# Second layer's weights split part by part on three engines, last stage's last step reordered

**Trace summary.** One profiled execution on the slowest core, in us unless ns is written; L12 is line 12 of the kernel. 1 busy time (PEld: TensorE's weight loads), 2 busy tenths in 40 slices (PEclk: granted clock), 3 DMA queues, 4 the chain that ended last, 5 costly groups with the idle time before them and its releaser, 6 DMA issues.

```text
span 1244.2 us, 29755 instructions
## 1 busy us (share of the span) xinstructions
PE 1176.8 (95%) x10914; PEld 989.1 (79%) x10914; DVE 908.0 (73%) x1771; ACT 818.7 (66%) x2459; POOL 551.7 (44%) x535
## 2 busy tenths in 40 slices
PE   4799999999999888899999999999999999999997
PEld 3577788887877677788888888888888888888675
DVE  4779989889897757876667667666767676666564
ACT  3588978989786747566665565566665655656443
POOL 3446556646462326533433433334333334344343
PEclk9999999999999999999999999999999999999999
DMA  3250000000000000000000000000000100000011
GB/s 106 95 222 19 14 14 18 13 13 8 14 11 6 1 19 9 2 10 1 2 10 1 2 10 1 2 10 1 11 1 2 57 1 1 2 1 2 18 50 37
DMA packets 18574, 25.38 MB, mean 20 GB/s; under 512 B 1424, under 2 KB 17040, under 8 KB 17936
## 3 DMA queue, kind: packets, MB, share of 16 engines
q1 hardware_dynamic: 18448, 23.69, 5.8%
HBM read 21.58 MB, written 2.10 MB: 19 GB/s over the span
## 4 chain that ended last, share of the span: by engine, by line
PE 57%; ACT 2%; DVE 2%; issue 1%; DMA 0%; SPq 0%; ACTq 0%
PE psum L1801 14%; PE psum L1853 9%; PE psum L1836 9%; PE psum L1820 8%; PE psum L1803 7%; PE psum L1863 3%; ACT prob L1957 2%; PE psum L1322 1%; PE psum L1386 1%; DVE wzl L2134 1%; PE psum L1336 1%; PE psum L1887 1%; PE psum L1872 1%; PE psum L1879 1%; PE psum L1364 1%
## 5 line engine op out<-in xcount | busy, mean ns | idle before, releaser
L1741 POOL TENSOR_TENSOR prob<-prob,l_z_inv 128x512 f32<-128x512 f32 x256 | 264.8, 1046 | 385.9 <-DVE l_z_inv L2057 385.8
L1957 ACT ACTIVATE prob<-psum,l_neg_max 128x256 f32<-128x256 f32 x512 | 238.9, 481 | 203.4 <-DVE l_neg_max L2050 203.4
L794 ACT ACTIVATE ring_e<-ring_e,neg_max 128x128 f32<-128x128 f32 x512 | 164.3, 406 | 15.1 <-DVE neg_max L973 15.0
L2050 DVE TENSOR_REDUCE l_neg_max<-psum 128x2 f32<-128x512 f32 x256 | 158.7, 683 | 11.2 <-PE psum L1820 11.1
L1836 PE MATMUL psum<-ident,prob 128*128 128x128 f32 x1024 | 134.5, 273 | 7.1 <-ACT prob L1957 7.1
L1836 PEld LDWEIGHTS psum<-ident,prob 128*128 128x128 f32 x1024 | 116.8, 141 | 19.3 <-issue 9.9
L478 POOL TENSOR_TENSOR ring_e<-ring_e,cross_add 128x512 f32<-128x512 f32 x64 | 85.1, 1347 | 91.8 <-DVE ring_e L968 91.8
L1853 PE MATMUL psum<-pT,vs 128*64 128x256 f32 x1024 | 124.6, 385 | 0.0
L478 POOL TENSOR_TENSOR ring_e<-ring_e,self_add 128x512 f32<-128x512 f32 x64 | 85.9, 1356 | 62.1 <-DVE ring_e L968 61.5
L1957 ACT ACTIVATION_READ_ACCUMULATOR prob<-psum,l_neg_max 128x1 f32 x512 | 108.1, 211 | 0.0
L2081 DVE SCALAR_TENSOR_TENSOR kl<-psum,kh 128x512 fp32r<-128x512 f32 x64 | 44.3, 692 | 87.3 <-ACT kh L1979 87.3
(11 more groups left out here) (208 smaller groups left out, 3217.1 us busy)
## 6 DMA issues: line engine op xcount, KB each, us to landing
wz_raw<-wz_in SPq DMA_DIRECT2D x2, 1536.0 KB, 14.7
wi_raw<-wi_in SPq DMA_DIRECT2D x2, 1536.0 KB, 20.5
x_in<-x SPq DMA_DIRECT2D x8, 256.0 KB, 2.8
cT<-ctxT SPq DMA_DIRECT2D x8, 256.0 KB, 2.9
w<-w_in SPq DMA_DIRECT2D x2, 1024.0 KB, 8.7
l_ub<-ctx_in SPq DMA_DIRECT2D x8, 256.0 KB, 2.8
cg<-ctx_in SPq DMA_DIRECT2D x4, 512.0 KB, 4.0
out<-fin SPq DMA_DIRECT2D x8, 256.0 KB, 2.1
```

The costliest lines, as they stand in the source:

```text
L794: last = nc.scalar.activation(e, e, ACT.Exp, bias=neg_max[:, n % RE, h:h + 1])
L1741: pool.tensor_tensor(e, e, z_inv[:, t % RE, h, :].unsqueeze(2).broadcast_to([P, 2, D]), ALU.mult)\
L1957: last = nc.scalar.activation(prob[:, t % RE, h, qt * D:(qt + 1) * D], score_bank[b][h][:, qt * D:(qt + 1) * D], ACT.Exp, bias=neg_max[:, ...
L2050: nc.vector.tensor_reduce(neg_max[:, t % RE, h, :], score_bank[b][h].rearrange("p (t c) -> p t c", t=2), AX.X, ALU.max, negate=True).then_ ...
```

**Timings so far.**

- time, median of 3 runs: 1245.84 us (1245.05 to 1247.12)
- profiled execution: 1245.98 us, its span 1244.2 us
- TensorE (PE) busy: 1176.8 us, 95%
- VectorE (DVE) busy: 908.0 us, 73%
- ScalarE (ACT) busy: 818.7 us, 66%
- GpSimd (POOL) busy: 551.7 us, 44%
- TensorE busy, 560 to 574 us (second round): 14.00 of 14 us
- last output instruction of VectorE: 1240.84 us, for 0.75 us

**Computes.**

```python
# L1, for each half s of the 256 columns, with its own weights
h = Wqkv_s @ z1ss[:, :, s] + Winj_s @ u1ss[:, :, s]        # [b, 3*16*64, 128] each
q, k, v = split(h)
prob = softmax((q + r_w_bias) . k * 64 ** -0.5)             # 16 heads, 256 x 256
x = Wo @ (prob . v) + bo + z1ss; layer norm over the 128 rows
# L2, two batches at a time in the kernel
x2 = v . softmax(q . k)^T + x1
# L3: no softmax, so theta.(phi.g) is formed as a small matrix first
out = gamma * inv_std * (W_w @ (g phi^T / 256)^T theta + w_b - mean) + beta + x2
```

**Patch.** In the first round ScalarE rounds only the two `wz` tensors of a part, VectorE rounds the two `wi` tensors, and GpSimd takes all four remainders. The parts are dealt to the steps by a table. VectorE's clearing of `y` moves ahead of the rounds. In the last step of the last stage the product with V goes to banks 0 and 1 (`psum[:, 0:2]`), the order on TensorE is changed, `hw` has two buffers, and the last output is computed and stored batch by batch.

```diff
-    hw = sb("hw", [P, P])
+    hw = sb("hw", [P, 2, P])
-    product = psum[:, 4:6, 0:D]
+    def product(n):
+        return psum[:, 4:6, 0:D] if n < HALVES - 1 else psum[:, 0:2, 0:D]
 ...
+        def store_last():
+            n = HALVES - 1
+            for b in range(2):
+                sp.wait_ge(out_made, n + 1 + b)
+                sp.dma_start(v["out"].rearrange("b p d -> p b d")[:, 2 * n + b, :], fin[:, n % 2, b, :])\
+                    .then_inc(last_written[b], 16)
 ...
         def last_maps(n):
             pe.wait_ge(*work.out(("h", n)))
             pe.wait_ge(*work.out(("t", n)))
+            if n > 0:
+                pe.wait_ge(out_made, n)
 ...
         def times_v(n):
             for b in range(2):
                 pe.wait_ge(copied[b], n + 1)
             if n == 0:
                 pe.wait_ge(*joins["product_free"])
-            else:
+            elif n < HALVES - 1:
                 pe.wait_ge(out_made, n)
 ...
         def step(n):          # TensorE
-            if n + 1 < HALVES:
-                scores(n + 1)
+            if n == HALVES - 1:
+                gram(n)
+                turn(n)
+                thetas(n - 1)
+                heads(n)
+                times_v(n)
+                last_maps(n - 1)
+                return
+            scores(n + 1)
 ...
         def step(n):          # VectorE
             more = n + 1 < HALVES
+            if not more:
+                turned_out(n)
+                add_x(n)
+                output(n - 1)
+                return
 ...
         def end():            # VectorE
-            output(HALVES - 1)
+            ...
+            for b in range(2):
+                nc.vector.scalar_tensor_tensor(out=fin[:, n % 2, b, :], in0=last_map[:, b, :], scalar=bn[:, 2:3],
+                                               in1=x2b[:, n % 2, b, :], op0=ALU.mult, op1=ALU.add)\
+                    .then_inc(out_made, 1)
 ...
+        IN_TURN = [(2, 3), (4,), (5,), (6,), (7, 8), (9,), (), ()]
 ...
         def rounded(name):
             n = "v" + name[1] if name[0] == "v" else "qk" + name[1]
-            return 2 * (PARTS.index(n) + 1) if n in PARTS else 0
+            if n not in PARTS:
+                return ()
+            k = PARTS.index(n) + 1
+            return ((z_lo_made, 2 * k), (i_lo_made, 2 * k)) if k <= AT_ONCE else ((lo_later, 4 * (k - AT_ONCE)),)
 ...
+            def rest_later(n):          # GpSimd
+                for m, (hi, lo, raw) in enumerate(tensors):
+                    pool.wait_ge((z_hi_later, i_hi_later)[m // 2], 2 * (n - AT_ONCE) + m % 2 + 1)
+                    pool.tensor_tensor(part(lo, n), part(raw, n), part(hi, n).bitcast(F32), ALU.subtract)\
+                        .then_inc(lo_later, 1)
             def body(i, first, last):
                 for n in range(PAIRS):
                     for b in range(NB):
                         for h in range(2):
                             norm(i, NB * n + b, h)
-                        t = NB * n + b
-                        if first and t < len(PARTS) - AT_ONCE:
-                            rest_part(t + AT_ONCE)
+                    if first:
+                        for m in IN_TURN[n]:
+                            rest_later(m)
 ...
+            def round_later(n):         # ScalarE
+                for hi, lo, raw in tensors[0:2]:
+                    nc.scalar.copy(part(hi, n), part(raw, n)).then_inc(z_hi_later, 1)
 ...
+            def round_later(n):         # VectorE
+                for hi, lo, raw in tensors[2:4]:
+                    nc.vector.tensor_copy(part(hi, n), part(raw, n)).then_inc(i_hi_later, 1)
 ...
                     if first:           # VectorE, at the end of step n
-                        for m in range(NB * n, NB * n + NB):
-                            if 0 < m <= len(PARTS) - AT_ONCE:
-                                rest_part(m - 1 + AT_ONCE)
-                    if n == T_Y:
-                        if first:
-                            nc.vector.memset(y[:, :, :], 0.0).then_inc(y_done.sem, 1)
-                        else:
-                            residual(i)
+                        for m in IN_TURN[n]:
+                            round_later(m)
+                    if n == T_Y and not first:
+                        residual(i)
 ...
+            nc.vector.memset(y[:, :, :], 0.0).then_inc(y_done.sem, 1)
             rounds(dve, body, tail)
```

More of the change, by code:

```diff
@@ L1195, in third_stage @@
     score_bank = [[psum[:, 2 * k + b, :] for b in range(2)] for k in range(2)]
-    product = psum[:, 4:6, 0:D]
+    def product(n):
+        return psum[:, 4:6, 0:D] if n < HALVES - 1 else psum[:, 0:2, 0:D]
     last_map = psum[:, 4:6, D:2 * D]
     def step_fills(n):
+        if n == HALVES - 1:
+            return [("g", n), ("t", n - 1), ("h", n)]
         names = [("t", n - 1)] if n > 0 else []
@@ L1225, in third_stage @@
     out_written = [sem(f"out{k}_written") for k in range(2)]
+    last_written = [sem(f"last{b}_written") for b in range(2)]
     def half(b):
@@ L1256, in sync @@
                 load(n // 2 + 2)
-            store(n)
-        for k in range(2):
-            sp.wait_ge(out_written[k], 16 * (HALVES // 2))
+            if n < HALVES - 1:
+                store(n)
+        store_last()
+        sp.wait_ge(out_written[0], 16 * (HALVES // 2))
+        sp.wait_ge(out_written[1], 16 * (HALVES // 2 - 1))
+        for b in range(2):
+            sp.wait_ge(last_written[b], 16)
     def gpsimd(pool):
@@ L1371, in last_maps @@
             pe.wait_ge(*work.out(("t", n)))
+            if n > 0:
+                pe.wait_ge(out_made, n)
             for b in range(2):
-                last = mm(last_map[:, b, :], hw[half(b), :], theta[half(b), :], start=True, stop=True)
+                last = mm(last_map[:, b, :], hw[half(b), n % 2, :], theta[half(b), :], start=True, stop=True)
             last.then_inc(maps_done, 1)
@@ L1385, in times_v @@
                 for kt in range(2):
-                    last = mm(product[:, b, :], vpg[:, n % 2, b, kt, 0:P], pT[:, b, kt * D:(kt + 1) * D],
+                    last = mm(product(n)[:, b, :], vpg[:, n % 2, b, kt, 0:P], pT[:, b, kt * D:(kt + 1) * D],
                               start=kt == 0, stop=kt == 1)
@@ L1462, in read_heads @@
             act.wait_ge(*work.full(("h", n)))
-            if n > 0:
-                act.wait_ge(maps_done, n)
-            nc.scalar.copy(hw[:, :], work.psum(("h", n))[:, 0:P]).then_inc(work.reads(("h", n)), 1)
+            if n > 1:
+                act.wait_ge(maps_done, n - 1)
+            nc.scalar.copy(hw[:, n % 2, :], work.psum(("h", n))[:, 0:P]).then_inc(work.reads(("h", n)), 1)
         def step(n):
+            if n == HALVES - 1:
+                read_gram(n)
+                turned_out(n)
+                read_thetas(n - 1)
+                read_heads(n)
+                return
             if n > 0:
@@ L1516, in add_x @@
                 dve.wait_ge(x2_biased, n - 1)
-            nc.vector.tensor_tensor(x2[:, n % 2, :, :], product, xs[:, 2 * n:2 * n + 2, :], ALU.add)\
+            nc.vector.tensor_tensor(x2[:, n % 2, :, :], product(n), xs[:, 2 * n:2 * n + 2, :], ALU.add)\
                 .then_inc(x2_made, 1)
@@ L1548, in end @@
         def end():
-            output(HALVES - 1)
+            n = HALVES - 1
+            dve.wait_ge(maps_done, n + 1)
+            dve.wait_ge(x2_biased, n + 1)
+            dve.wait_ge(out_written[n % 2], 16 * (n // 2))
+            for b in range(2):
+                nc.vector.scalar_tensor_tensor(out=fin[:, n % 2, b, :], in0=last_map[:, b, :], scalar=bn[:, 2:3],
+                                               in1=x2b[:, n % 2, b, :], op0=ALU.mult, op1=ALU.add)\
+                    .then_inc(out_made, 1)
         return maxima, inverse_sums, read_values, step, end
@@ L1655, in layers123 @@
             "weights_hi_made", "z_weights_lo_made", "i_weights_lo_made", "wo_hi_made", "wo_lo_made"))
+        z_hi_later, i_hi_later, lo_later = (sem(n) for n in (
+            "z_weights_hi_later", "i_weights_hi_later", "weights_lo_later"))
         FILLS = [("q1", "k1", "v0b1"), ("q2", "k2", "v1b0"), ("q3", "k3", "v1b1", "mean"),
@@ L1788, in project @@
                 ps = work.psum(name)
-                if i == 0 and rounded(name):
-                    pe.wait_ge(z_lo_made, rounded(name))
-                    pe.wait_ge(i_lo_made, rounded(name))
+                if i == 0:
+                    for w in rounded(name):
+                        pe.wait_ge(*w)
                 pe.wait_ge(*work.free(name, i))
@@ L2017, in body @@
                     if first:
-                        for m in range(NB * n, NB * n + NB):
-                            if m + AT_ONCE < len(PARTS):
-                                round_part(m + AT_ONCE)
+                        for m in IN_TURN[n]:
+                            round_later(m)
             read_queries_keys3, exponentials3, step3, end3 = scalar3(act)
```

**Predicted.** TensorE was taken to bound nearly the whole kernel, but not the second layer's first round. First round and tail were subtracted: 1245.8 - 5.0 - 1.7 = 1239.1 us, range 1236.5 to 1242.8 us.

**Outcome.** Change in run time: -0.26%.

| kernel | time, us | ratio to the kernel before (95% interval) |
|---|---|---|
| before | 1246.06 (13 runs) | 1 |
| changed | 1243.04 (13 runs) | 0.9974 (0.9966 to 0.9981) |

The change gains 3.0 us; the forecast was 6.7 us. The profiled execution of the changed kernel took 1244.36 us, with a span of 1242.4 us, against 1244.2 us before.

What follows compares the result with a forecast made beforehand.

Steps and rivals of the forecast that it cites:

- TensorE is idle for 5.8 us between 476 and 518 us: Second layer's first round: TensorE idle 5.8 of 42 us, VectorE's weight remainders on the chain, next maxima queued behind them.
- VectorE's casts cost about half of a 0.84 us remainder: Second layer's first round: a VectorE cast priced at about half a 0.84 us remainder, so VectorE fits inside TensorE's step.
- GpSimd gets sixteen more subtractions: Second layer's first round: GpSimd makes all remainders, with idle time in two of three stretches, nearly full in the first.
- Parts are spread over six steps instead of four: Second layer's first round: the weight parts go over six pair steps instead of four; no separate size given.
- 5 us back from the first round: Second layer's first round: 5 us expected back; part of the idle time belongs to the pipeline's start and stays.
- 1.7 us from the tail: Kernel's end: 1.5 us from free banks and transposes moved ahead of the projection, perhaps 0.2 us from storing per batch.
- The strongest way to a slower kernel: First round: GpSimd's remainders hold up each next projection about 1.5 us in six steps, ending at 1253 us; slower 0.04.

**Why the prediction was wrong in its size.**

The direction was right, the size was not: 6.7 us were forecast, and 3.0 us measured (1246.06 to 1243.04 us, ratio 0.9974, interval 0.9966 to 0.9981). The time, 1243.04 us, lies just above the range of 1236.5 to 1242.8.

**The main cause** is one pair step of the second layer's first round. At the end of pair step 4 (counted from 0) VectorE has two parts of the weights to cast (four casts) and the layer norm's four diagonal blocks to make ahead of the next maxima, while GpSimd subtracts eight remainders. These VectorE instructions, which read and write the on-chip memory (SBUF), become about three times as long while GpSimd works: the casts took 2.54 us and the blocks 2.82 us, and with GpSimd held back until they were done 0.89 and 0.87 us. TensorE then waits 2.60 us for the exponentials of the scores of step 5. The interval from the scores of step 5 to those of step 6 grew from 10.89 to 15.49 us, and took back 4.6 of the 5.8 us won until then. With GpSimd held back in that one step the kernel took 1239.19 us, ratio 0.9937 (0.9917 to 0.9957); with no part in that step, 1240.22 us; with one diagonal block instead of four, 1240.00 us. All three ratios lie below that of the changed kernel, intervals and all.

The steps of the prediction:

- *TensorE is idle for 5.8 us between 476 and 518 us because VectorE's remainders stand ahead of the maxima.* Right. Two of the three windows of 14 us are without idle time after the change, and the first round was 5.8 us ahead by its sixth scores. About 0.5 us of it may be another's: VectorE's clearing of `y`, 0.48 us on the chain ahead of the maxima of step 2, moved ahead of the round too. No run has it apart.
- *VectorE's casts cost about half of a 0.84 us remainder, and VectorE fits inside TensorE's step.* This step failed. A cast's median was 0.75 us in the changed kernel; four took 0.89 us in all once GpSimd was held back. I took half of a remainder's time and left out what GpSimd does at the same time, although the trace before had the sign of it: the same remainder took VectorE from 0.41 to 1.26 us there. Two took 0.75 us in all where GpSimd was idle, and the four that gave the 0.84 us each stood beside its work.
- *GpSimd gets sixteen more subtractions and has the idle time for them.* Right for GpSimd itself, whose remainders took about 0.73 us each; TensorE's weight loads waited for them three times in the whole round, for about 0.4 us each, and the 2.60 us of the stall were not such a wait. Wrong for what they do to VectorE. I counted each engine's idle time by itself.
- *Parts are spread over six steps instead of four, so each step is lighter.* Too coarse. Two of the six steps still have two parts. One is step 0, where four casts took 3.00 us in place of two remainders of 1.57 us, and the interval from step 1 to step 2 grew from 9.64 to 11.06 us. The other is step 4, the step with the diagonal blocks, where VectorE had had one part (two remainders, 0.75 us) before. The prediction did not look at what else VectorE has there.
- *5 us back from the first round.* Mis-sized by this. With the first round's part of the change alone the kernel took 1245.16 us against 1246.63, ratio 0.9989 (0.9980 to 0.9998), so about 1.4 us, with an interval from 0.2 to 2.5.
- *1.7 us from the tail: 1.5 from a last product with V that no longer waits for the output ahead of it, 0.2 from the output by batch.* Right: 1.7 and 0.2 us in the traces of both kernels that have this part. With the tail's part alone the kernel took 1244.41 us against 1245.93, ratio 0.9990 (0.9977 to 1.0002), which by itself would not settle its size.
- *The strongest way to a slower kernel: GpSimd's remainders come too late for the projections.* It did not happen. In the stall, the projection that needs the remainders of step 4 ran ahead of TensorE's wait. Only when GpSimd was held back did TensorE wait long for a remainder, 2.18 us.

The Trainium skill has the rule for this. "SBUF — State Buffer", section "Who interferes with whom", says that VectorE's casts and `tensor_scalar` can enter a mode that takes the pair of SBUF ports it shares with GpSimd, that one of the two engines then waits for the whole instruction of the other, and that `tensor_reduce` on trn2 never contends. By that rule the casts and the diagonal blocks should be stretched and the maxima not, and the runs agree: 2.54 and 2.82 us against 0.89 and 0.87 us, and 2.47 against 2.48 us for the maxima. The traces show the durations and who worked at the same time, not the ports.

A part of the loss is the clock's, about a microsecond. TensorE was idle for 2.60 us before the transposes of that step, and the granted clock was then 0.66 and 0.77 of full speed in two windows of 3 us. With one diagonal block the idle time was 0.55 us and the clock of the 14 us window 1.00, and the kernel gained 3.0 us where VectorE had saved 2.07. That the difference is the clock fits the transposes (1.09 us against 0.63 for four). What the clock costs by itself can be read from two executions with the same instructions in the first round, the kernel before and the one with the tail's part alone. Behind the same idle stretch of 1.86 us the clock was 1.00 in one and 0.68 and 0.75 in the other (two windows of 3 us), and the interval between two scores was 14.20 and 15.34 us.

What stays open: how much of the interval from step 1 to step 2 (1.4 us longer than before) is the same contention. The four casts of step 0 took 3.00 us beside GpSimd's remainders, but GpSimd was not held back there.

**What to carry to other kernels.**

Before moving work to an engine with idle time, look at what its neighbour does in the same microseconds. VectorE and GpSimd were not two separate budgets here: a remainder moved to GpSimd made VectorE's casts and diagonal blocks about three times as long. A queue's work ahead of the instruction on the critical path has to be added up for each step, with all that stands there (here the diagonal blocks), not as a mean over the round. And one added wait, which held the less urgent engine back, was worth more than the move of the work had been: 2.8 us by the starts of the scores and 3.9 by the medians, against 1.4 us for the move.

**What the runs showed of the hardware.**

- While GpSimd subtracted in on-chip memory, VectorE's casts of 128x256 took about 0.61 to 0.75 us and its 128x128 blocks 0.70 us, alone 0.22 us each (0.89 and 0.87 us for four). Both came close to the length of one GpSimd subtraction, about 0.73 us, whatever their own size, as if the two took turns one for one.
- GpSimd hardly paid for it: its pairs of subtractions took 1.47 to 1.51 us beside those casts and blocks, and 1.40 to 1.43 us without.
- VectorE's reductions from PSUM were untouched: 2.47 us for four beside GpSimd's work or without.
- An idle stretch of 2.60 us on TensorE was followed by a granted clock of 0.66 and 0.77 in two windows of 3 us; one of 0.55 us was not followed by any fall. Behind stretches of 1.8 to 2.0 us the clock fell in some executions and stayed at 1.00 in others, with the same instructions. A fall cost 1.1 us in one case (15.34 us for an interval of 14.20) and 0.6 in another (11.66 for 11.04).
